# Couples of heads in the wide attentions: another bank for the guard's product, context minima read from PSUM, three projection banks, output products brought forward

## The chip, the cores and the metric

One Trainium2 chip, 8 cores. Two cores share one batch element (512 rows by 128 features); each works through the whole decoder alone and keeps half of the rows at the end. The metric is the device time of the slowest core in microseconds. TensorE is written PE (its weight loads PEld), VectorE DVE, ScalarE ACT, GpSimd POOL.

## The reference

Four layers, each x += attn(norm(x)), x += cross attention(norm(x), context), x += feed-forward(norm(x)). The change touches only the three attentions with heads 64 wide:

```python
# L1_xattn: 16 heads, keys and values from 512 rows AND the 77 context rows
w = jax.nn.softmax(einsum('bhqd,bhkd->bhqk', q * scale, k * scale)); out = (w @ v) @ Wo
# L2_xattn: 8 heads, the same with 512 + 77 keys; rope on one side of the keys
# L3_attn: 16 heads, causal, each core has 256 of the 512 query rows; + b_out
sim = where(causal, mask_value, q @ k.T); out = (softmax(sim - max) @ v) @ w_out.T + b_out
```

## The kernel before

The class `Wide` serves these three stages. Heads go in couples (g = 0, 1, ...: 8 couples in L1_xattn, 4 in L2_xattn, 8 in L3_attn). The method `plan` writes out by hand one list of steps, and every engine walks its own part of this same list in order, so the list sets the order on every queue:

- `pair` (L2120): the projection of q, k or context k ("kc") for a couple; ACT copies the high part (L2138), DVE subtracts for the low part (L2178), POOL copies (L2154, L2156). Couple 0 has three PSUM banks (7, 6, 5) for it, all later ones only bank 7, so a projection waits until DVE has read the one before.
- `v` (L2190): the value projections, in banks 2 to 4 in turn, copied by ACT (L2198).
- `score` (L2216, mask L2219, context L2212): queries by keys, in banks 0 and 1 in turn; DVE takes the negated row maximum (L2241). For the context keys it writes minima into the SBUF tile `max_ctx` (L2235) and a second DVE instruction takes the minimum with the guard so far (L2238).
- `guard` (L2255): PE turns the guard (the value that is subtracted before exp) into a row, in bank 6; ACT copies it to `q_low` (L2265). In a stage with context it waits for L2238 of both heads. From couple 2 on it also waits for all reciprocals of the couple two before it, since the sums stand in bank 6 too.
- `expo` (L2284, L2285, mask L2288): keys by queries, less the guard, in banks 2 and 3; ACT takes exp (L2302); POOL adds the exps over key tiles (L2317 to L2330).
- `value` (L2344): exps by values, two heads side by side, in banks 4 and 5.
- `sum` (L2360, L2364) in bank 6, `invert` (DVE, L2373), `divide` (DVE, L2380) into `o`.

While couple g is in expo, the scores of g+1, the projections of g+2 and the sums of g-1 are spread over its 2 * I slots (I key steps: 5, 5 and 2 in the three stages). A couple ends with `guard` of g+1 and then the last `value` step of g. After the last couple, `output_tensor` multiplies all couples' `o` by the output weights (L2458), tile by tile of rows in banks 0 to 3, and DVE adds to x (L2472). L522 is an idle product that keeps PE running between stages.

Of the kernel before, what the change touches and what calls it, by code (L numbers as in the profile page):

```python
# [19 lines left out]
NC = 77  # L20
# [208 lines left out]
def packs(w):  # L229
# [162 lines left out]
WARM_NORM, WARM_NORM_AGAIN, WARM_FEATURES, WARM_SCORE, WARM_END, WARM_OUT = 8, 8, 2, 2, 8, 3  # L392
WARM_ROPE, WARM_OPERANDS = 8, 4
# [17 lines left out]
    wide=["ctx_ready", "ones_filled", "pair_projected", "ctx_rotated", "values_made", "values_kept", "guard_ready", "sums_made",  # L411
# [6 lines left out]
class Core:  # L418
# [5 lines left out]
    def __init__(self, nc, ctx, dram, layouts):  # L424
# [27 lines left out]
        self.max_ctx = sb("max_ctx", [128, 2, NT])  # L452
# [1513 lines left out]
class Wide:  # L1966
# [21 lines left out]
    def plan(self):  # L1988

        last, I = self.couples - 1, len(self.step_tiles)  # L1990
        scores = lambda g: [("score", 2 * g + part, t) for t in self.score_tiles for part in range(2)] if g <= last else []
# [94 lines left out]
    def pair_bank(self, kind, g):  # L2086
        return self.sub.core.ps[:, (7, 6, 5)[self.kinds.index(kind)] if g == 0 else 7, :]
# [25 lines left out]
    def pair_tensor(self, e, kind, g):  # L2113

        co, s, w = self.sub.core, self.sub.s, self.sub.w
        if g:
            e.wait_ge(s["low"], 2 * self.pair_job(kind, g))
# [63 lines left out]
    def v_bank(self, n):  # L2181
        return self.sub.core.ps[:, 2 + n % 3, :]

    def v_tensor(self, e, t, half, n):

        co, s, w = self.sub.core, self.sub.s, self.sub.w
        if n >= 3:
            e.wait_ge(s["values_kept"], n - 2)
# [11 lines left out]
    def score_tensor(self, e, h, t, n):  # L2200
# [25 lines left out]
    def score_vector(self, e, h, t, n):  # L2226
# [6 lines left out]
        if t == "ctx":  # L2233
            out = co.max_ctx[:, n % 2, :]
            e.tensor_reduce(out, bank[:, 0:self.tiles * 80].rearrange("p (i k) -> p i k", k=80)[:, :, 0:NC], AX.X,  # L2235
                            ALU.max, negate=True).then_inc(s["maximum"], 1)
            e.wait_ge(s["maximum"], n + 1)
            e.tensor_tensor(g, g.bitcast(F32), out, ALU.min).then_inc(s["guard_ready"], 1)  # L2238
# [4 lines left out]
    def guard_tensor(self, e, g):  # L2243

        co, s = self.sub.core, self.sub.s
        if self.ctx:
            e.wait_ge(s["guard_ready"], 2 * g + 2)
        else:
            e.wait_ge(s["maximum"], self.score_count(g))
        if g >= 2:  # L2250
            e.wait_ge(s["inverted"], self.tiles * (g - 1))
        elif g == 1:
            e.wait_ge(s["guarded"], 2)
        for i in range(self.tiles):
            last = e.matmul(co.ps[:, 6, i * 128:i * 128 + 128], co.guard_narrow[:, g % 2, i, :], co.quad("identity_r"),  # L2255
# [3 lines left out]
    def guard_scalar(self, e, g):  # L2259
# [3 lines left out]
        for part in range(2):  # L2263
            row = 64 + 32 * part
            e.activation(co.q_low[64:65, self.q_cols(2 * g + part)], co.ps[row:row + 1, 6, 0:self.nq], ACT.Copy)\  # L2265
                .then_inc(s["guarded"], 1)

    def expo_tensor(self, e, h, i, n):
# [4 lines left out]
        else:  # L2273
            e.wait_ge(s["values_kept"], len(self.halves))
# [59 lines left out]
    def value_tensor(self, e, g, i, n):  # L2334

        co, s = self.sub.core, self.sub.s
        e.wait_ge(s["probs"], 2 * n + 2)
        if i == 0 and g >= 2:
# [43 lines left out]
    def tensor(self, e):  # L2382
# [5 lines left out]
        for step in self.steps:  # L2388
# [13 lines left out]
            elif kind == "sum":  # L2402
                self.sum_tensor(e, step[1])

# [13 lines left out]
    def vector(self, e, link):  # L2418

        s, last = self.sub.s, self.couples - 1  # L2420
        for step in self.steps:
# [3 lines left out]
            elif kind == "score":  # L2425
                self.score_vector(e, step[1], step[2], n)
# [20 lines left out]

    def output_tensor(self, e):
# [5 lines left out]
        for g in range(last + 1):  # L2454
            for i in range(self.tiles):
                if g == last:
                    e.wait_ge(s["weighed"], last + i + 1)
                ins = e.matmul(co.ps[:, i, 0:128], co.o[:, g * N + i * 128:g * N + i * 128 + 128],  # L2458
                               w("wo")[:, g * 128:g * 128 + 128], start=g == 0, stop=g == last and "bo" not in self.sub.at,
                               skip_group_check=True)  # L2460
                if g == last:
                    if "bo" in self.sub.at:
                        ins = e.matmul(co.ps[:, i, 0:128], co.c("ones")[:, 0:128], w("bo"), start=False, stop=True,
                                       skip_group_check=True)
                    ins.then_inc(s["out"], 1)

    def output_vector(self, e, link, into):

        co, s = self.sub.core, self.sub.s
        for i in range(self.tiles):  # L2470
            e.wait_ge(s["out"], i + 1)
            link(e.tensor_tensor(into[:, i, :], into[:, i, :], co.ps[:, i, 0:128], ALU.add))  # L2472
# [702 lines left out]
```

## Time and profile before

| | us |
|---|---|
| median of 3 runs | 915.52 (912.62 to 937.79) |
| the profiled execution | 915.16 |
| its span on core 2, the slowest | 913.3 |
| spans of the 8 cores | 903.4 to 913.3 |
| granted PE clock, mean by core | 0.890 to 0.902 |
| L1_xattn, L2_xattn, L3_attn on core 2 | about 285 to 470, 595 to 698, 717 to 838 |

A clock of 1.00 is 2.4 GHz, and 0.50 is 1.2 GHz; a stretch between has some of both. In the timelines a time is the start from the span's beginning, and the bracket is PE's idle time before the instruction and who ended it.

### The profile page before, as it was taken

How to read it: one execution, taken by the hardware profiler on the slowest of the kernel's cores; microseconds unless marked ns; L12 is line 12 of the kernel's file. 1: busy time of each engine (PE TensorE's matmuls, PEld its weight loads, DVE VectorE, ACT ScalarE, POOL GpSimd, SP SyncE). 2: the span in 40 equal slices, each digit the busy share in tenths (PEclk: the TensorE clock that was granted, in tenths of full speed). 3: DMA queues.
4: the chain of work that ended last, by engine and by line, in shares of the span. 5: the costliest groups of instructions: out<-in, count | busy, mean ns of one | idle time of the engine just before them, and what ended most of it. 6: DMA issues, size and time to landing. Idle time of an engine off the chain costs nothing. (4 is left out here: it accounts for less than half of the span.)

```text
span 913.3 us, 11184 instructions; the slowest of 8 cores (903.4 to 913.3 us)
## 1 busy us (share of the span) xinstructions
PE 783.3 (86%) x3924; PEld 457.5 (50%) x3939; DVE 480.6 (53%) x1056; ACT 387.3 (42%) x709; POOL 240.4 (26%) x334
## 2 busy tenths in 40 slices
PE   1999788889987898899987989878898888789888
PEld 0665435655423444444454546534445465567467
DVE  2545463676716676767545334466654554442443
ACT  1345442453665554444423654444441442321342
POOL 1120000022103385555610000125551253331100
PEclk9799977988999998988999999998999985766789
DMA  5000210020000000000011001000002100002300
GB/s 142 1 1 1 96 36 0 8 86 1 1 1 26 1 0 1 1 0 1 1 41 41 1 13 50 10 1 0 1 1 95 35 1 1 1 1 79 118 1 6
DMA packets 3345, 20.60 MB, mean 23 GB/s; under 512 B 653, under 2 KB 1114, under 8 KB 2522
## 3 DMA queue, kind: packets, MB, share of 16 engines
q1 hardware_dynamic: 3290, 19.89, 6.6%
q8 instruction: 32, 0.52, 0.2%
q14 instruction: 23, 0.19, 0.1%
HBM read 19.75 MB, written 0.13 MB: 22 GB/s over the span
## 5 line engine op out<-in xcount | busy, mean ns | idle before, releaser
L2302 ACT ACTIVATE v<-ps 128x512 f32<-128x512 f32 (+2 forms) x152 | 83.2, 562 | 98.6 <-PE ps L2285 63.2
L2241 DVE TENSOR_REDUCE guard_narrow<-ps 128x1 fp32r<-128x512 f32 (+1 forms) x128 | 80.7, 651 | 84.2 <-PE ps L2216 46.8
L1451 ACT ACTIVATE v<-ps 128x512 f32<-128x512 f32 (+2 forms) x137 | 87.8, 678 | 61.7 <-PE ps L1392 59.5
L2284 PE MATMUL ps<-q_high,k_both 128*128 128x512 f32 (+4 forms) x184 | 91.7, 499 | 3.9 <-issue 2.2
L2330 POOL TENSOR_TENSOR p<-p,v 128x512 f32<-128x512 f32 (+1 forms) x68 | 84.8, 1273 | 6.2 <-ACT v L2302 4.6
L2344 PE MATMUL ps<-v 128*64 128x512 f32 (+5 forms) x368 | 83.4, 556 | 0.1
L1480 DVE TENSOR_REDUCE guard_narrow<-ps 128x2 fp32r<-128x1024 f32 (+4 forms) x68 | 63.4, 970 | 30.4 <-PE ps L1355 29.9
L1392 PE MATMUL ps<-q_units,k_pads 128*128 128x512 f32 (+4 forms) x256 | 74.4, 386 | 2.7 <-ACT v L1451 2.3
L2373 DVE RECIPROCAL sums<-ps 128x128 f32<-128x128 f32 x64 | 59.0, 938 | 30.0 <-PE ps L2360 19.9
L2285 PE MATMUL ps<-q_low,k_high 65*128 65x512 f32 (+4 forms) x184 | 74.3, 404 | 0.0
L522 PE MATMUL ps<-idle,identity_b 128*128 128x512 bf16 x207 | 61.9, 440 | 14.4 <-PEq L1923 4.6
L2216 PE MATMUL ps<-k_both,q_high 128*128 128x512 f32 (+1 forms) x128 | 63.1, 523 | 5.3 <-POOL k_high L2156 4.9
L2284 PEld LDWEIGHTS ps<-q_high,k_both 128*128 128x128 f32 x184 | 43.3, 235 | 41.6 <-issue 28.3
L1392 PEld LDWEIGHTS ps<-q_units,k_pads 128*128 128x128 f32 x256 | 44.5, 202 | 20.6 <-ACT v L1451 18.1
L2216 PEld LDWEIGHTS ps<-k_both,q_high 128*128 128x128 f32 x128 | 30.1, 236 | 35.3 <-DVE guard_narrow L2241 15.2
L2285 PEld LDWEIGHTS ps<-q_low,k_high 65*128 65x128 f32 x184 | 43.0, 234 | 7.8 <-issue 4.9
L1355 PE MATMUL ps<-k_pads,q_units 128*128 128x512 f32 (+3 forms) x128 | 44.6, 450 | 2.5 <-DVE guard_narrow L1480 2.5
L2154 POOL CAST q_high<-q_high 64x512 fp32r<-64x512 f32 (+1 forms) x40 | 20.9, 523 | 97.5 <-ACT q_high L2138 83.6
L1411 PE MATMUL ps<-v,v_narrow 128*32 128x512 f32 (+4 forms) x512 | 44.0, 448 | 0.9 <-ACT v L1451 0.9
L522 PEld LDWEIGHTS ps<-idle,identity_b 128*128 128x128 bf16 x222 | 23.5, 111 | 39.5 <-issue 25.2
L2178 DVE TENSOR_TENSOR k_both<-ps,k_both 64x512 fp32r<-64x512 f32 (+1 forms) x56 | 32.2, 575 | 19.8 <-ACT k_both L2138 18.6
L2255 PE MATMUL ps<-quads,guard_narrow 128*128 128x128 f32 x64 | 14.0, 338 | 31.9 <-DVE guard_narrow L2238 17.0
(381 smaller groups left out, 1396.2 us busy)
## 6 DMA issues: line engine op xcount, KB each, us to landing
v<-in_L_ffn_gate_up SPq DMA_DIRECT2D x1, 2816.0 KB, 16.3
weights_odd<-in_L_ffn SPq DMA_DIRECT2D x1, 2135.0 KB, 9.8
weights_odd<-in_L_attn SPq DMA_DIRECT2D x1, 2113.0 KB, 8.2
weights_odd<-in_L_xattn SPq DMA_DIRECT2D x1, 2050.0 KB, 10.1
weights_odd<-in_L_ffn SPq DMA_DIRECT2D x1, 1540.0 KB, 8.1
weights_odd<-in_L_xattn SPq DMA_DIRECT2D x1, 1359.0 KB, 7.7
weights_odd<-in_L_attn_g SPq DMA_DIRECT2D x1, 912.5 KB, 5.1
weights_even<-in_L_attn_l SPq DMA_DIRECT2D x1, 896.5 KB, 5.2
```

The source lines that it names most:

```text
L522: e.matmul(self.ps[:, bank, :], self.identity_b[:, :], self.idle[:, :], start=True, stop=True, skip_group_check=True)
L1392: last = e.matmul(ps[:, bank, at:at + wide], self.pad(h)[:, kt * 128:kt * 128 + 128], self.q_unit(u)[:, first:first + wide], start=mask is ...
L1451: e.activation(out, src, ACT.Exp, scale=self.scale).then_inc(s["probs"], 1)
L1480: last = e.tensor_reduce(out, source, AX.X, ALU.max, negate=True)
L2216: last = e.matmul(bank[:, 0:m], co.q_high[:, qc + t * 128:qc + t * 128 + 128], co.k_both[:, self.k_cols(h, 0, m)], start=True, stop=self.p ...
L2241: e.tensor_reduce(g[:, t:t + 1], bank[:, 0:m], AX.X, ALU.max, negate=True).then_inc(s["maximum"], 1)
L2284: e.matmul(bank, co.k_both[:, k], co.q_high[:, qc:qc + m], start=True, stop=False, skip_group_check=True)
L2285: last = e.matmul(bank, co.k_high[0:65, k], co.q_low[0:65, qc:qc + m], start=False, stop=mask is None, skip_group_check=True)
L2302: e.activation(self.probs(n)[0:keys, 0:m], co.ps[0:keys, 2 + n % 2, 0:m], ACT.Exp, scale=self.scale)\
L2330: ins = e.tensor_tensor(out[0:keys, :], out[0:keys, :], p[0:keys, 0:self.nq], ALU.add)
L2344: last = e.matmul(co.ps[64 * part:64 * part + 64, 4 + g % 2, first:first + m], co.v[0:self.keys(t), self.v_cols(2 * g + part, t)], self.pr ...
L2373: e.reciprocal(co.sums[:, g % 2, at], co.ps[:, 6, at]).then_inc(s["inverted"], 1)
```

## The change

- `guard_tensor` and `guard_scalar` use bank 1 (a score bank) in place of bank 6. The wait for the reciprocals, and for couple 1 that for the copies, is gone; in their place the first score of a couple's second head waits until the guard before has been copied (`guarded`).
- `score_vector` for the context: L2235 writes its minima into columns 400 on of the score bank itself, `max_ctx` is gone, the second instruction reads them there and now gives `maximum` (the semaphore `guard_ready` is gone).
- `pair_bank`: couple 1 also has banks 7, 6 and 5; its projections wait only for DVE's read of the same kind of couple 0.
- `plan`: the last value projection comes after the first guard, in bank 4; the first expo steps wait for all value copies but it. `divide` of g-1 comes after `guard` of g+1. In the last couple's slots stand `early` steps: output products of all couples but the last two, for row tiles 0 to 2 (18, 6 and 12 of them; each is two PE instructions).
- `output_tensor` does the rest, in banks 0, 1, 7 and 3 for the four row tiles.
- Constants named WARM_SCORE and the like that nothing used are gone.

```diff
-        steps += values + early + [("guard", 0)]
+        steps += values[:-1] + early + [("guard", 0)] + values[-1:]
...
-                slots[places[-1] + 1 if I > 2 else 3].append(("divide", g - 1))
+            if g == last:
+                for n, (c, i) in enumerate(self.early):
+                    slots[1 + n * (2 * I - 1) // len(self.early)].append(("early", c, i))
...
             if g < last:
                 steps.append(("guard", g + 1))
+            if g:
+                steps.append(("divide", g - 1))
             steps.append(("value", g, I - 1))
...
-        return self.sub.core.ps[:, (7, 6, 5)[self.kinds.index(kind)] if g == 0 else 7, :]
+        return self.sub.core.ps[:, (7, 6, 5)[self.kinds.index(kind)] if g <= 1 else 7, :]
...
+        if t == self.score_tiles[0] and h % 2 and h > 1:
+            e.wait_ge(s["guarded"], h - 1)
...
-            out = co.max_ctx[:, n % 2, :]
-            e.tensor_reduce(out, bank[...], AX.X, ALU.max, negate=True).then_inc(s["maximum"], 1)
-            e.wait_ge(s["maximum"], n + 1)
-            e.tensor_tensor(g, g.bitcast(F32), out, ALU.min).then_inc(s["guard_ready"], 1)
+            out = bank[:, 400:400 + self.tiles]
+            link(e.tensor_reduce(out, bank[...], AX.X, ALU.max, negate=True))
+            e.tensor_tensor(g, g.bitcast(F32), out, ALU.min).then_inc(s["maximum"], 1)
...
-        if self.ctx:
-            e.wait_ge(s["guard_ready"], 2 * g + 2)
-        else:
-            e.wait_ge(s["maximum"], self.score_count(g))
-        if g >= 2:
-            e.wait_ge(s["inverted"], self.tiles * (g - 1))
-        elif g == 1:
-            e.wait_ge(s["guarded"], 2)
+        e.wait_ge(s["maximum"], self.score_count(g))
         for i in range(self.tiles):
-            last = e.matmul(co.ps[:, 6, i * 128:i * 128 + 128], ...
+            last = e.matmul(co.ps[:, 1, i * 128:i * 128 + 128], ...
...
+    def early_tensor(self, e, g, i):
+
+        s, last = self.sub.s, self.couples - 1
+        if (g, i) == self.early[0]:
+            e.wait_ge(s["weighed"], last - 1)
+        if (g, i) == (0, 1):
+            e.wait_ge(s["guarded"], self.heads)
+        self.out_product(e, g, i)
```

## Rows read from the trace of the kernel before

**Rows 1.** The page: granted PE clock in 40 equal slices of the span, in tenths

```profile
PEclk9799977988999998988999999998999985766789
```

**Rows 2.** Groups by line, PE: busy us, mean ns; idle before, by releaser

```profile
L2255 PE MATMUL ps<-quads,guard_narrow 128*128 128x128 f32 x64 | 14.0, 338 | 31.9 <-DVE guard_narrow L2238 17.0 <-DVE sums L2373 14.6
```

**Rows 3.** Timeline, L1_xattn, PE: first expo, then guards of couples 1, 2, 6, 7

```profile
309.22 0.47 PE L2284 MATMUL ps<-q_high,k_both 128*128 128x512 f32 x1 [0.95 <-ACT v L2198]
...
323.80 0.66 PE L2255 MATMUL ps<-quads,guard_narrow 128*128 128x128 f32 x4
...
343.56 0.66 PE L2255 MATMUL ps<-quads,guard_narrow 128*128 128x128 f32 x4 [2.26 <-DVE guard_narrow L2238]
...
428.68 0.66 PE L2255 MATMUL ps<-quads,guard_narrow 128*128 128x128 f32 x4 [2.24 <-DVE guard_narrow L2238]
...
447.03 0.66 PE L2255 MATMUL ps<-quads,guard_narrow 128*128 128x128 f32 x4
```

**Rows 4.** Windows: length, busy us by engine (instructions), granted PE clock, DMA

```profile
324.00:344.00 20.00, 17.58 (x74) 8.67 (x73) 15.51 (x23) 9.89 (x18) 15.85 (x17) 1.00 0.00 1
...
429.00:447.00 18.00, 17.89 (x64) 8.87 (x62) 10.34 (x18) 7.15 (x12) 8.88 (x8) 0.81 0.00 0
...
739.00:750.00 11.00, 7.90 (x60) 5.57 (x60) 7.14 (x12) 4.80 (x11) 7.01 (x16) 1.00 0.01 1
...
765.00:781.00 16.00, 13.56 (x58) 9.13 (x58) 6.55 (x12) 4.44 (x10) 5.34 (x12) 0.60 0.00 1
...
821.00:832.00 11.00, 11.00 (x59) 7.93 (x59) 2.32 (x5) 3.99 (x8) 3.34 (x8) 0.50 0.01 2
```

**Rows 5.** Timeline, L1_xattn, DVE and POOL: before guard 0, and before guard 3

```profile
303.16 0.17 DVE L2238 TENSOR_TENSOR guard_narrow<-guard_narrow,max_ctx 128x4 fp32r<-128x4 f32 x1
...
362.12 3.71 POOL L2330 TENSOR_TENSOR p<-p,v 128x512 f32<-128x512 f32 x3
...
362.52 0.90 DVE L2238 TENSOR_TENSOR guard_narrow<-guard_narrow,max_ctx 128x4 fp32r<-128x4 f32 x1
...
364.65 1.21 DVE L2238 TENSOR_TENSOR guard_narrow<-guard_narrow,max_ctx 128x4 fp32r<-128x4 f32 x1
```

**Rows 6.** Timeline, L2_xattn, PE: guards of couples 0, 1, 2, 3

```profile
618.08 1.12 PE L2255 MATMUL ps<-quads,guard_narrow 128*128 128x128 f32 x4 [2.34 <-DVE guard_narrow L2238]
...
638.04 0.66 PE L2255 MATMUL ps<-quads,guard_narrow 128*128 128x128 f32 x4 [1.46 <-DVE guard_narrow L2238]
...
658.41 1.12 PE L2255 MATMUL ps<-quads,guard_narrow 128*128 128x128 f32 x4 [2.13 <-DVE guard_narrow L2238]
...
676.79 0.66 PE L2255 MATMUL ps<-quads,guard_narrow 128*128 128x128 f32 x4
```

**Rows 7.** Timeline, L3_attn: guards of couples 1, 2, 7, and DVE ahead of guard 6

```profile
738.82 0.44 PE L2255 MATMUL ps<-quads,guard_narrow 128*128 128x128 f32 x2
...
749.80 0.41 PE L2255 MATMUL ps<-quads,guard_narrow 128*128 128x128 f32 x2 [2.95 <-DVE sums L2373]
...
803.84 0.69 DVE L2241 TENSOR_REDUCE guard_narrow<-ps 128x1 fp32r<-128x512 f32 x1 [0.31 <-PE ps L2219]
...
806.99 1.77 DVE L2373 RECIPROCAL sums<-ps 128x128 f32<-128x128 f32 x2
...
820.79 0.66 PE L2255 MATMUL ps<-quads,guard_narrow 128*128 128x128 f32 x2 [0.27 <-DVE sums L2373]
```

**Rows 8.** Timeline, ends of L1_xattn and of L3_attn: output products, last divide, additions

```profile
462.07 7.41 PE L2458 MATMUL ps<-weights_odd,o 128*128 128x128 f32 x64
...
466.74 0.29 DVE L2380 TENSOR_TENSOR o<-ps,sums 128x128 f32<-128x128 f32 x1
...
468.85 1.25 DVE L2472 TENSOR_TENSOR x<-x,ps 128x128 f32<-128x128 f32 x4 [1.81 <-PE ps L2458]
...
831.86 3.90 PE L2458 MATMUL ps<-weights_odd,o 128*128 128x128 f32 x30
...
837.12 0.29 DVE L2472 TENSOR_TENSOR x_own<-x_own,ps 128x128 f32<-128x128 f32 x1 [0.61 <-PE ps L2463]
```

More of the change, by code:

```diff
@@ L1990, in plan @@
         last, I = self.couples - 1, len(self.step_tiles)
+        self.early = [(c, i) for c in range(last - 1) for i in range(min(self.tiles, 3))]
         scores = lambda g: [("score", 2 * g + part, t) for t in self.score_tiles for part in range(2)] if g <= last else []
@@ L2115, in pair_tensor @@
         co, s, w = self.sub.core, self.sub.s, self.sub.w
-        if g:
+        if g == 1:
+            e.wait_ge(s["low"], 2 * self.pair_job(kind, 0) + 2)
+        elif g:
             e.wait_ge(s["low"], 2 * self.pair_job(kind, g))
@@ L2233, in score_vector @@
         if t == "ctx":
-            out = co.max_ctx[:, n % 2, :]
-            e.tensor_reduce(out, bank[:, 0:self.tiles * 80].rearrange("p (i k) -> p i k", k=80)[:, :, 0:NC], AX.X,
-                            ALU.max, negate=True).then_inc(s["maximum"], 1)
-            e.wait_ge(s["maximum"], n + 1)
-            e.tensor_tensor(g, g.bitcast(F32), out, ALU.min).then_inc(s["guard_ready"], 1)
+            out = bank[:, 400:400 + self.tiles]
+            link(e.tensor_reduce(out, bank[:, 0:self.tiles * 80].rearrange("p (i k) -> p i k", k=80)[:, :, 0:NC], AX.X,
+                                 ALU.max, negate=True))
+            e.tensor_tensor(g, g.bitcast(F32), out, ALU.min).then_inc(s["maximum"], 1)
         else:
@@ L2264, in guard_scalar @@
             row = 64 + 32 * part
-            e.activation(co.q_low[64:65, self.q_cols(2 * g + part)], co.ps[row:row + 1, 6, 0:self.nq], ACT.Copy)\
+            e.activation(co.q_low[64:65, self.q_cols(2 * g + part)], co.ps[row:row + 1, 1, 0:self.nq], ACT.Copy)\
                 .then_inc(s["guarded"], 1)
@@ L2273, in expo_tensor @@
         else:
[L2274 removed]
+            e.wait_ge(s["values_kept"], len(self.halves) - 1)
         if i == 0:
@@ L2403, in tensor @@
                 self.sum_tensor(e, step[1])
+            elif kind == "early":
+                self.early_tensor(e, step[1], step[2])
     def scalar(self, e):
@@ L2425, in vector @@
             elif kind == "score":
-                self.score_vector(e, step[1], step[2], n)
+                self.score_vector(e, link, step[1], step[2], n)
             elif kind == "invert":
@@ L2446, in gpsimd, with out_bank, out_product @@
                 added += self.expo_gpsimd(e, step[1], step[2], step[3])
+    def out_bank(self, i):
+        return self.sub.core.ps[:, (0, 1, 7, 3)[i], 0:128]
+    def out_product(self, e, g, i):
+        co, w, last = self.sub.core, self.sub.w, self.couples - 1
+        return e.matmul(self.out_bank(i), co.o[:, g * N + i * 128:g * N + i * 128 + 128], w("wo")[:, g * 128:g * 128 + 128],
+                        start=g == 0, stop=g == last and "bo" not in self.sub.at, skip_group_check=True)
+    def early_tensor(self, e, g, i):
[5 more added lines that the diff above has]
+        self.out_product(e, g, i)
     def output_tensor(self, e):
@@ L2453, in output_tensor @@
         e.wait_ge(s["weighed"], last)
-        for g in range(last + 1):
+        for g in range(last):
             for i in range(self.tiles):
[L2456 to L2459, printed above, removed]
-                               skip_group_check=True)
[L2461 to L2465, printed above, removed]
+                if (g, i) not in self.early:
+                    self.out_product(e, g, i)
+        for i in range(self.tiles):
+            e.wait_ge(s["weighed"], last + i + 1)
+            ins = self.out_product(e, last, i)
+            if "bo" in self.sub.at:
+                ins = e.matmul(self.out_bank(i), co.c("ones")[:, 0:128], w("bo"), start=False, stop=True,
+                               skip_group_check=True)
+            ins.then_inc(s["out"], 1)
     def output_vector(self, e, link, into):
```

18 lines of the change are left out of this document (9 added, 9 removed).

## The prediction

> **What bounds the kernel now.** I read in this order: the page (where is PE not at its full clock), the groups of PE by line (which lines have idle time before them), the timeline of PE from guard to guard in the three wide stages, the windows for the granted clock of these couples, and last the DVE and POOL rows just ahead of a guard.
>
> PE is the engine that the wide stages run on: in the windows it is busy most of the time and the others have slack. The page shows its clock high nearly everywhere, but low in slices 33 to 37 (5, 7, 6, 6, 7), which are 753 to 867 us and so mostly L3_attn [rows 1]. The groups name one PE line with much idle time before it: the guard's product, 31.9 us, for DVE each time: 17.0 us for the context minimum L2238 and 14.6 us for the reciprocals L2373 [rows 2]. PE's queue is in order, so all that comes behind the guard waits too.
>
> The timelines give the rhythm. In L1_xattn the guard of couple 1 goes out without a wait, that of couple 2 after 2.26 us; those of couples 3 to 6 wait in the same way, and that of couple 7 does not [rows 3]. In L2_xattn the gaps are 2.34, 1.46 and 2.13 us [rows 6]. In L3_attn the gap is 2.95 us at couple 2, for the reciprocals, and alike at couples 3 to 6 [rows 7].
>
> The idle time is the smaller half of the price. The couple of L1_xattn that began without a wait ran at clock 1.00; the one after the last long gap had 0.81 [rows 4]. In L3_attn the couple between the guards of 738.82 and 749.80 ran at 1.00, the one in 765 to 781, which starts behind a gap, at 0.60 [rows 4, 7]. So a stall is followed by a stretch at 1.2 GHz, and what I count below is guard to guard, with both in it.
>
> **The context minimum (L1_xattn, L2_xattn).** L2238 is an instruction on 4 elements a row. It takes 0.17 us while POOL is idle, and 0.90 and 1.21 us while POOL adds: POOL's three additions from 362.12 take 3.71 us, 1.24 each, so they end near 363.36, 364.60 and 365.83, and the two DVE instructions end at 363.42 and 365.86 [rows 5]. It ends when POOL's current addition does. In the new form one of its inputs is in PSUM. That form of it is not in the trace. Bounds: 0.17 us if only the SBUF inputs make it wait, 1.21 us if it waits as before. I take 0.17, the row nearest in size, because the two ends that meet POOL's say that what stretches it is POOL's traffic in SBUF.
>
> The Trainium skill, page "SBUF — State Buffer", section "Who interferes with whom", says that a two-input VectorE operation competes with GpSimd's reads only if both inputs are in SBUF, and that one with at most one SBUF input does not compete; the rows at 362 us agree for the old form, and no row shows the new one. By that rule the sum is the one below; by the old duration it would be the second rival.
>
> Before guard 3 the order on DVE is reduce, L2238, reciprocal, reduce, L2238. With both at 0.17 the chain ends 0.73 + 1.04 = 1.8 us earlier [rows 5], and of the gap of about 2.2 us some 0.45 us stays, since a reciprocal (1.77 us for two [rows 7]) still lies between. `maximum` now comes after L2238 and not after the reduce, so two scores wait 0.2 us longer; they have slots to spare.
>
> **L1_xattn, couples.** Clean length of a couple: 343.56 - 323.80 - 2.26 = 17.5 us, at clock 1.00 [rows 3, 4]. From 343.56 to 447.03 there are five couples in 103.5 us: four whole ones, clean 70.0, and one without projections. That one took 18.35 us at clock 0.81, so 38% of it, some 6.9 us, was at half clock, and half of that was lost: clean 15.0. The clean sum is 85.0; saved 18.5, and the first gap of 2.26. With 0.45 left at six guards (2.7): **-18.0 us**.
>
> **L2_xattn, couples.** Clean: 658.41 - 638.04 - 2.13 = 18.2 us; the first has no sums (four products of 512 columns, at 2.4 GHz 0.9 us by estimate): 17.3; the third has no projections and is as long as its like, 15.0. Together 50.5 of 58.7 us [rows 6], so 8.2; couple 2's guard keeps about 1.0 us. **-7.2 us**.
>
> **L3_attn, couples.** The guard waits for the last reciprocal because its bank holds the sums. The maxima it really needs are there much earlier: the last reduce ends at 804.53, the reciprocals at 808.76 [rows 7]. In bank 1 it goes as soon as PE comes to it: the whole gap goes. Next late is ACT (the guard's copy) or DVE: it has 7.1 us of work in a couple whose PE work is 10.98 - 2.95 = 8.0 us [rows 4, 7], and reciprocals and divide now run into the next couple, whose first maxima stand behind them. I give 0.3 us for that: 8.3 us a couple. Couple 1's: 11.0 to 8.3, saves 2.7. From 749.80 to 820.79 there are 71.0 us with four whole couples and one without projections (8.0 less 1.0, my estimate for their 1536 columns and the small gaps between): new 4 x 8.3 + 7.0 = 40.2 [rows 7], saves 30.8. The last couple, 820.79 to 831.86, is at clock 0.50, all at 1.2 GHz, in this trace [rows 4], so 11.1 becomes 5.6, before the early products. This holds if PE keeps its full clock. For it: the one couple that started without a long gap kept 1.00 over its 8.0 us of work.
>
> **The early products.** A product is 7.41 / 64 = 0.116 us an instruction [rows 8]. Moved: 36, 12 and 24 instructions, 4.2, 1.4 and 2.8 us, into last couples that have neither scores nor projections ahead. But PE has hardly a gap there, so they push the last sum later by their full length. What they leave is small, since the end is DVE's chain: in L1_xattn the last sum ends at 462.07, the last divide at 467.03, and PE's 64 products cover it until 469.5; the additions end at 470.10 [rows 8]. After: additions directly behind the divide, 467.03 + 1.3 = 468.3, saves 1.8, costs 4.2: **+2.4 us**. L2_xattn: 32 products (3.7 us) are shorter than DVE's 5 us chain already; nothing to save, **+1.4 us**. L3_attn: 831.86 to 837.41, 5.5 us, becomes one chain of two reciprocals and divides (2.4), a product, the bias and an addition, 3.5; saves 2.0, costs 2.8, and the last couple saves 11.1 - 5.6 = 5.5: together -4.7 us. Bounds for the early products: nothing, if small gaps in the last couples take them all in, to their full 8.4 us.
>
> **The rest.** The last value projection behind the first guard: the first expo waited for exactly that copy (0.95 us, the last of it) [rows 3]. Between nothing and 2.5 us (product, its wait and copy); I take **-1.5** in L1_xattn and nothing in the others, where other waits end last. Three projection banks for couple 1: at most the 2.34 us ahead of guard 0 in L2_xattn [rows 6]; DVE's own queue follows, so nothing. `divide` behind the guard: no instruction more; DVE does nothing for the guard in between. The new wait of the second head's first score stands in front of the scores and expos of the same slot; between the guard and that score PE has a value step and the two products of an expo, about as long as ACT's two copies: nothing.
>
> **Sum.** L1_xattn -18.0 + 2.4 - 1.5 = -17.1; L2_xattn -7.2 + 1.4 = -5.8; L3_attn -2.7 - 30.8 - 4.7 = -38.2; together -61.1 us. Against the profiled execution's 915.2 us, which is 0.4 below the median, that is **854 us**.
>
> **Rivals.**
> *The clock of L3_attn stays low.* For it: the page shows it there for 100 us; in 821 to 832 all ran at half clock though the gap before was only 0.27 us at 820.79 [rows 4, 7]; and this stage has many small products. Then a whole couple lasts what one lasts at low clock without its gap: about 13.1 us, the window from 765 to 781 less its gap (16.0 - 2.95). 5 x 13.1 + 11.6 + 11.1 + 3.6 (early, slower) + 4.0 (end) = 95.8 against 98.6 now: 2.8 saved in place of 38.2, 889 us. Half and half gives 872. Against it: each low stretch begins behind a gap. The skill's page "TensorE: Matmul & The Clock Gate", section "A second HAM failure mode: psum-queue depth-cycling", tells of short idle times between groups of products that let the clock swing between its levels though no gap is long; with 0.3 us left in each couple it would be this rival. The couple at 1.00 speaks against it.
> *L2238 stays as long as it is.* Then the gaps of L1_xattn and L2_xattn stay, and 18.0 + 7.2 are not gained: 879 us. For it: no row shows the new form. Against: the ends that meet POOL's.
> *Slower.* The gaps only move: with the guard early, the first expo of the next couple waits for ACT's copy, which stands behind the copies of k and the exps, and PE idles as long as before; the clock too stays as it is. Then only the early products are left, 8.4 us less the 3.8 at the ends: 920 us. It decides if ACT comes to the guard's copy over 2.9 us late in L3_attn and over 1.8 us in the others. ACT is busy 9.9 of 20 and 4.8 of 11 us in these couples [rows 4], so this is unlikely.
>
> **Chances.** Forecast, 840 to 864: 0.58. L3_attn's clock low in part or wholly, 864 to 889: 0.22. L2238 unchanged, 870 to 885: 0.08. Both in part, 889 to 912: 0.05. Slower: 0.03. Better than 840 (early products for nothing, no gap left, the start 2 us better): 0.04. Range 840 to 887. Faster by over 2%, below 897 us: 0.92; within 2%, about what a measurement can tell from no change: 0.06; slower: 0.02.
>
> **What the profile should show.** L2238 near 0.17 us; idle before L2255 from 31.9 to under 5 us, none for L2373; guards 17.5 to 18 us apart in L1_xattn, 8 to 9 in L3_attn, with clock 1.00 there; the last couples longer by 4.2, 1.4 and 2.8 us; PE waiting for `o` at the ends. The prediction is wrong if the clock in L3_attn stays near 0.6, if L2238 stays near 1 us, or if a new wait for ACT's L2265 stands before L2284.

## Result, and the profile of the changed kernel

The changed kernel takes **854.41 us** (median of 4 runs, 850.84 to 863.32), the kernel before beside it 914.07 us (911.46 to 937.79): a ratio of **0.9371**, 95% interval 0.9278 to 0.9464. The forecast was 854 us. The execution profiled took 853.68 us; its slowest core, core 1, has a span of 851.9 us, against 913.3 us for core 2 before. Medians and ranges here and below are over all executions of a kernel; the ratios leave out the disturbed ones, in which some cores ran much longer than the others at a lower clock.

The page, granted PE clock in 40 slices of the span, answers to [rows 1]: the low slices of L3_attn are gone.

```profile
PEclk9789995997999999999998999998899899996899
```

The groups of PE and of DVE by line, as [rows 2]. The guard's line had 31.9 us of idle time before it; 4.2 us are left, all for the context minimum (now L2244), none for the reciprocals (now L2374).

```profile
L2254 PE MATMUL ps<-quads,guard_narrow 128*128 128x128 f32 x64 | 12.5, 309 | 4.2 <-DVE guard_narrow L2244 4.2
...
L2244 DVE TENSOR_TENSOR guard_narrow<-guard_narrow,ps 128x4 fp32r<-128x4 f32 x24 | 3.9, 162 | 0.8
```

The timeline of PE from guard to guard. The first three lines are L1_xattn, couples 1, 2 and 7 [rows 3], the next four L2_xattn [rows 6], the last three L3_attn, couples 1, 2 and 7 [rows 7]. In L1_xattn the guards are 17.8 us apart with 0.32 us of waiting each. L3_attn shows no wait before a guard at all.

```profile
320.49 0.66 PE L2254 MATMUL ps<-quads,guard_narrow 128*128 128x128 f32 x4
338.30 0.66 PE L2254 MATMUL ps<-quads,guard_narrow 128*128 128x128 f32 x4 [0.32 <-DVE guard_narrow L2244]
...
425.08 0.66 PE L2254 MATMUL ps<-quads,guard_narrow 128*128 128x128 f32 x4
...
596.61 1.12 PE L2254 MATMUL ps<-quads,guard_narrow 128*128 128x128 f32 x4 [1.73 <-DVE guard_narrow L2244]
615.30 0.66 PE L2254 MATMUL ps<-quads,guard_narrow 128*128 128x128 f32 x4
634.39 0.66 PE L2254 MATMUL ps<-quads,guard_narrow 128*128 128x128 f32 x4 [0.85 <-DVE guard_narrow L2244]
649.88 0.66 PE L2254 MATMUL ps<-quads,guard_narrow 128*128 128x128 f32 x4
...
712.29 0.44 PE L2254 MATMUL ps<-quads,guard_narrow 128*128 128x128 f32 x2
720.25 0.44 PE L2254 MATMUL ps<-quads,guard_narrow 128*128 128x128 f32 x2
...
762.08 0.44 PE L2254 MATMUL ps<-quads,guard_narrow 128*128 128x128 f32 x2
```

The windows of such couples [rows 4] show the clock at 1.00 in L1_xattn and L3_attn. The one couple below it is couple 0 of L2_xattn: 0.82 from guard 0 to guard 1. Its low part lies at the start, at 0.50 from 594 to 603 and so already before guard 0 goes out at 596.61, in a stretch with two waits for DVE (1.21 us until 593.01, then the 1.73 us that are left before the guard).

```profile
320.50:338.30 17.80, 17.32 (x73) 8.42 (x71) 13.13 (x23) 9.89 (x18) 14.11 (x16) 1.00 0.00 1
...
410.00:425.00 15.00, 14.85 (x63) 7.07 (x61) 9.99 (x18) 7.15 (x12) 10.02 (x9) 1.00 0.00 1
594.00:603.00 9.00, 6.55 (x19) 4.76 (x18) 4.01 (x11) 2.99 (x6) 0.63 (x2) 0.50 0.00 0
...
737.50:746.00 8.50, 7.86 (x62) 5.51 (x58) 6.33 (x12) 4.31 (x11) 5.20 (x13) 1.00 0.01 2
```

Ahead of guard 3 of L1_xattn, on DVE and on POOL [rows 5]: the two minima take 0.16 us each while POOL's three additions run from 354.26 to 357.99.

```profile
354.26 3.73 POOL L2329 TENSOR_TENSOR p<-p,v 128x512 f32<-128x512 f32 x3
...
354.50 0.16 DVE L2244 TENSOR_TENSOR guard_narrow<-guard_narrow,ps 128x4 fp32r<-128x4 f32 x1
354.57 0.95 DVE L2374 RECIPROCAL sums<-ps 128x128 f32<-128x128 f32 x1
355.44 0.42 DVE L2242 TENSOR_REDUCE ps<-ps 128x4 f32<-128x308 f32 x1
355.90 0.16 DVE L2244 TENSOR_TENSOR guard_narrow<-guard_narrow,ps 128x4 fp32r<-128x4 f32 x1
```

The end of L1_xattn [rows 8]. Right behind the last sum PE does the 24 products that were not brought forward and need no wait, then it waits for `o`; the additions stand directly behind the last divide.

```profile
444.02 3.13 PE L2457 MATMUL ps<-weights_odd,o 128*128 128x128 f32 x24
447.85 0.49 PE L2457 MATMUL ps<-weights_odd,o 128*128 128x128 f32 x2 [0.70 <-DVE o L2381]
...
448.91 1.24 DVE L2492 TENSOR_TENSOR x<-x,ps 128x128 f32<-128x128 f32 x4
```

Span for span, the 61.4 us lie here (each term is a difference of landmarks in the two timelines; the head is what comes ahead of the first projections of L1_xattn, the tail what follows L3_attn's additions):

| stretch | before | after | difference | forecast |
|---|---|---|---|---|
| head | 285.70 | 285.24 | -0.5 | 0 |
| L1_xattn, first projections to guard 1 | 38.10 | 35.25 | -2.9 | -1.5 |
| L1_xattn, guard 1 to 7 | 123.23 | 104.59 | -18.6 | -18.0 |
| L1_xattn, guard 7 to last addition | 23.07 | 25.07 | +2.0 | +2.4 |
| on to guard 0 of L2_xattn | 147.98 | 146.46 | -1.5 | 0 |
| L2_xattn, guard 0 to 3 | 58.71 | 53.27 | -5.4 | -7.2 |
| L2_xattn, guard 3 to last addition | 21.16 | 22.27 | +1.1 | +1.4 |
| on to guard 1 of L3_attn | 40.87 | 40.14 | -0.7 | 0 |
| L3_attn, guard 1 to 7 | 81.97 | 49.79 | -32.2 | -33.5 |
| L3_attn, guard 7 to last addition | 16.62 | 13.53 | -3.1 | -4.7 |
| tail | 75.9 | 76.3 | +0.4 | 0 |

The table sets core 2 against core 1, and the cores of one execution differ in these rows. Over all eight, L1_xattn from guard 1 to 7 took 121.80 to 124.68 us before and 104.59 to 104.66 after, L2_xattn from guard 0 to 3 57.90 to 61.60 and 53.09 to 53.31, L3_attn from guard 1 to 7 81.93 to 83.69 and 49.77 to 49.81. The row up to guard 0 of L2_xattn, which no edit touches, took 146.02 to 147.98 and 144.86 to 147.52: its -1.5 is within what cores differ by.

### The profile page after: what moved, and what is told of

Read it like the earlier page. It is cut to its first block and busy times, and to the rows that moved or that the text cites. A ratio compares the mean times of both kernels' runs of the same rounds, so it can differ in the third digit from the quotient of the medians.

```text
span 851.9 us, 11202 instructions; the slowest of 8 cores (846.8 to 851.9 us)
## 1 busy us (share of the span) xinstructions
PE 749.6 (88%) x3939; PEld 433.7 (51%) x3939; DVE 466.3 (55%) x1056; ACT 387.7 (46%) x709; POOL 240.3 (28%) x334
## 5 line engine op out<-in xcount | busy, mean ns | idle before, releaser
L2301 ACT ACTIVATE v<-ps 128x512 f32<-128x512 f32 (+2 forms) x152 | 84.0, 563 | 76.4 <-PE ps L2284 56.0
L2283 PE MATMUL ps<-q_high,k_both 128*128 128x512 f32 (+4 forms) x184 | 81.1, 441 | 1.6 <-issue 1.2
L2345 PE MATMUL ps<-v 128*64 128x512 f32 (+5 forms) x368 | 76.8, 511 | 1.3 <-ACT v L2301 1.2
L520 PE MATMUL ps<-idle,identity_b 128*128 128x512 bf16 x222 | 67.4, 449 | 11.1 <-PEq L1921 4.0
L2374 DVE RECIPROCAL sums<-ps 128x128 f32<-128x128 f32 x64 | 59.0, 939 | 31.9 <-PE ps L2361 17.4
L2284 PE MATMUL ps<-q_low,k_high 65*128 65x512 f32 (+4 forms) x184 | 65.7, 357 | 0.0
L2223 PE MATMUL ps<-k_both,q_high 128*128 128x512 f32 (+1 forms) x128 | 54.8, 456 | 9.8 <-POOL k_high L2161 4.9
L2283 PEld LDWEIGHTS ps<-q_high,k_both 128*128 128x128 f32 x184 | 35.7, 194 | 28.1 <-issue 22.3
L2223 PEld LDWEIGHTS ps<-k_both,q_high 128*128 128x128 f32 x128 | 24.9, 196 | 41.1 <-DVE guard_narrow L2247 22.5
L2183 DVE TENSOR_TENSOR k_both<-ps,k_both 64x512 fp32r<-64x512 f32 (+1 forms) x56 | 32.2, 575 | 16.3 <-ACT k_both L2143 15.1
L2284 PEld LDWEIGHTS ps<-q_low,k_high 65*128 65x128 f32 x184 | 35.4, 192 | 6.3 <-issue 4.1
L1302 POOL TENSOR_SCALAR k_pads<-k_chunks,consts 128x512 fp32r<-128x512 f32 x28 | 18.9, 691 | 65.7 <-ACT k_chunks L1434 63.7
```

The source lines that it names most:

```text
L520: e.matmul(self.ps[:, bank, :], self.identity_b[:, :], self.idle[:, :], start=True, stop=True, skip_group_check=True)
L2223: last = e.matmul(bank[:, 0:m], co.q_high[:, qc + t * 128:qc + t * 128 + 128], co.k_both[:, self.k_cols(h, 0, m)], start=True, stop=self.p ...
L2283: e.matmul(bank, co.k_both[:, k], co.q_high[:, qc:qc + m], start=True, stop=False, skip_group_check=True)
L2284: last = e.matmul(bank, co.k_high[0:65, k], co.q_low[0:65, qc:qc + m], start=False, stop=mask is None, skip_group_check=True)
L2301: e.activation(self.probs(n)[0:keys, 0:m], co.ps[0:keys, 2 + n % 2, 0:m], ACT.Exp, scale=self.scale)\
L2345: last = e.matmul(co.ps[64 * part:64 * part + 64, 4 + g % 2, first:first + m], co.v[0:self.keys(t), self.v_cols(2 * g + part, t)], self.pr ...
```

## The experiments

The first four take the two waits one by one, and separate the gap from the clock. The theory is that of the prediction (each wait costs its stage its gap and the slow clock behind it); the rivals are a clock of L3_attn that is low by itself, and a minimum that stays long for another reason than POOL.

**The guard's bank alone** (the kernel before with these lines; the wait of the second head's score comes with it):

```
-        if g >= 2:
-            e.wait_ge(s["inverted"], self.tiles * (g - 1))
-        elif g == 1:
-            e.wait_ge(s["guarded"], 2)
-            last = e.matmul(co.ps[:, 6, i * 128:i * 128 + 128], ...
+            last = e.matmul(co.ps[:, 1, i * 128:i * 128 + 128], ...
```

> The kernel before with one part of the change: the guard's product in bank 1, without the wait for the reciprocals. The theory of the prediction: all of L3_attn's gain is in this part (couples 33.5 us, last couple back at full clock 5.5 us) and nothing of L1_xattn and L2_xattn, whose guards wait for the context minimum: 914 - 39 = 875 us, guards of L3_attn 8 to 9 us apart at clock 1.00, those of L1_xattn still 20 to 22 apart. Rival: the parts only work together (the new wait for the guard's copy, or a clock that stays low in L3_attn until the early products fill it): above 890 us.

Measured: 880.55 us, the median of 873.50, 873.78, 887.32 and 942.78; ratio 0.9555 (0.9493 to 0.9618). L3_attn from guard 1 to guard 7 takes 49.80 us (735.94 to 785.74), what the whole change has there (49.79). The cross attentions keep their gaps and their cost: by core 121.81 to 125.94 us in L1_xattn and 58.29 to 61.56 in L2_xattn. The two fastest executions, 873.50 and 873.78, are 1.2 to 1.5 us under the forecast of 875; the median is not the number to hold against it.

**The context minimum alone** (the kernel before, minimum in the score bank):

```
-            out = co.max_ctx[:, n % 2, :]
+            out = bank[:, 400:400 + self.tiles]
```

> The kernel before with one part of the change: the context minima written to and read from the score bank; the guard stays in bank 6 with all its waits. Theory: L1_xattn and L2_xattn gain their couples, 18.6 and 5.4 us in the trace after, so about 914 - 24 = 890 us; L3_attn unchanged. Rival (idle time alone, the clock is set by something else): the gaps before these guards, 17 us before, less 4 us after, 901 us. Second rival (the wait for the reciprocals then ends last in these stages too): no gain, 914 us.

Measured: 892.32 us, ratio 0.9756 (0.9711 to 0.9801). L1_xattn takes 104.59 us from guard 1 to 7 (320.35 to 424.94), to the hundredth what the whole change has; L3_attn keeps its stalls (86.16 us from guard 1 to 7). The forecast was 890. A guard and a window of its L3_attn:

```profile
755.02 0.66 PE L2251 MATMUL ps<-quads,guard_narrow 128*128 128x128 f32 x2 [1.92 <-DVE sums L2369]
...
739.50:755.00 15.50, 13.61 (x58) 9.01 (x59) 6.59 (x12) 4.44 (x10) 5.32 (x12) 0.52 0.00 1
```

So the two waits are separate: each edit gives its stages' whole gain, with or without the other.

**The wait kept, the gap filled** (the kernel before, L3_attn only, from couple 2 on):

```
         if g >= 2:
+            if self.pattern == "own":
+                co.keep_warm(e, 12, 0)
             e.wait_ge(s["inverted"], self.tiles * (g - 1))
```

> The kernel before, with 12 idle products of 512 columns (about 2.6 us at full clock) in L3_attn between the wait for the maxima and the wait for the reciprocals, from couple 2 on; they write to score bank 0, which nobody reads then. The waits stay. Theory (the low clock comes from the idle gap): L3_attn keeps 1.00, a couple lasts 8.0 + 3 = 11 us in place of 14.2 on average, the last couple 5.5 less: about 914 - 25 = 889 us. Rival (the clock is low because the stage's products are small and many, whatever the gap): no gain, 914 us or some us more, since the filling then lasts 5 us in a gap of 3.

Measured: 894.83 us, ratio 0.9763 (0.9641 to 0.9886). A guard and a window of L3_attn:

```profile
757.09 0.44 PE L2257 MATMUL ps<-quads,guard_narrow 128*128 128x128 f32 x2 [0.16 <-DVE sums L2375]
...
746.40:757.00 10.60, 10.52 (x70) 6.61 (x70) 6.50 (x11) 4.44 (x10) 5.33 (x12) 1.00 0.00 0
```

The guard still goes out when the reciprocals are done; PE only has idle products to do until then. The couples take 10.7 us at clock 1.00 in place of 13.8 to 16.1 at 0.61 to 0.75 (the four whole couples behind a gap), and the stretch from guard 1 to 7 falls from 81.97 to 62.42 us (735.52 to 797.94). Of the 32.2 us that L3_attn gained between these guards, **19.6 are the clock and 12.6 the gap**. This is the run that tells "PE idles" from "PE is slow because it idled". For L1_xattn no run does that. By its idle times (11.2 us before these guards, 1.6 after) some 9.6 of its 18.6 us would be gap and 9.0 clock, an estimate.

Not every gap is followed by a low clock. On the profiled core of this same kernel, the couple of L1_xattn behind the 2.26 us gap at 337.04 ran at 1.00, the one behind the 2.26 us at 356.79 at 0.85:

```profile
337.10:356.70 19.60, 17.27 (x70) 8.36 (x70) 15.46 (x24) 9.88 (x18) 12.94 (x14) 1.00 0.01 2
356.80:379.20 22.40, 20.17 (x70) 10.11 (x70) 15.58 (x24) 9.88 (x18) 12.96 (x14) 0.85 0.00 1
```

**The old wait put back** (the changed kernel, guard in bank 1):

```
         e.wait_ge(s["maximum"], self.score_count(g))
+        if g >= 2:
+            e.wait_ge(s["inverted"], self.tiles * (g - 1))
```

> The changed kernel with the guard in bank 1, but with the old wait for the reciprocals of the couple two before put back. Theory (it is this wait, not the bank, that costs): L3_attn has its gaps of about 3 us and its low clock again, 854 + 36 = 890 us; L1_xattn and L2_xattn as after. Rival (the bank itself mattered, for example DVE reading bank 6 beside PE's write): 854 us stays.

Measured: 893.62 us, ratio 0.9759 (0.9693 to 0.9824). A guard of L3_attn and the window behind it on core 6, the slowest, then a window of core 1:

```profile
736.99 0.66 PE L2256 MATMUL ps<-quads,guard_narrow 128*128 128x128 f32 x2 [2.74 <-DVE sums L2376]
...
737.00:753.00 16.00, 13.77 (x58) 9.22 (x58) 6.55 (x12) 4.44 (x10) 5.35 (x12) 0.56 0.00 1
...
753.20:769.00 15.80, 13.88 (x59) 9.21 (x59) 6.67 (x12) 4.44 (x10) 5.34 (x12) 0.51 0.00 1
```

From guard 1 to 7: 85.23 us on core 6, 35.4 more than without the wait. Cores 6 and 7 ran part of this stage at a clock of 0.81 that the other cores did not have (see the last section); four of those took 82.37 to 82.45, 32.6 more. One wait, with nothing else changed, brings back stall and low clock; the other bank gives nothing as long as the wait stands.

**The minimum back in SBUF** (the changed kernel; `out = co.max_ctx[:, n % 2, :]`), and the same with **POOL idle**: in L1_xattn and L2_xattn POOL adds 16 columns in place of 512, so this kernel leaves most of the sums of `p` out.

```
-            ins = e.tensor_tensor(out, self.probs(n - 2)[:, 0:self.nq], p[:, 0:self.nq], ALU.add)
+            ins = e.tensor_tensor(out[:, 0:16], self.probs(n - 2)[:, 0:16], p[:, 0:16], ALU.add)
```

> The changed kernel with the context minima back in an SBUF tile, all else as changed. Theory: the second instruction lasts 0.85 us in the median again, the gaps of about 2.2 us and the low clock behind them are back in L1_xattn and L2_xattn: 854 + 24 = 878 us. Rival (with the other parts in place the DVE chain has slack enough, since divide is out of it): within 5 us of the changed kernel.

> The context minima back in an SBUF tile, and POOL's additions of exps in L1_xattn and L2_xattn cut from 512 columns to 16 (the sums of exps are wrong then; POOL fills their tile with ones at the start). Theory (L2244 waits for POOL's reads of SBUF): with its inputs both in SBUF it lasts at most 0.3 us in the median, as next to no addition is in its way, and the guards go out with at most the 0.3 us gap of the changed kernel. Rival (reading the minima just written to SBUF is what takes long): 0.85 us in the median again whatever POOL does.

Measured with the minimum in SBUF: 884.19 us, ratio 0.9656 (0.9627 to 0.9685). DVE and POOL ahead of guard 3 of L1_xattn:

```profile
375.96 3.71 POOL L2330 TENSOR_TENSOR p<-p,v 128x512 f32<-128x512 f32 x3
...
376.17 1.08 DVE L2245 TENSOR_TENSOR guard_narrow<-guard_narrow,max_ctx 128x4 fp32r<-128x4 f32 x1
...
378.49 1.21 DVE L2245 TENSOR_TENSOR guard_narrow<-guard_narrow,max_ctx 128x4 fp32r<-128x4 f32 x1
```

The additions are 1.24 us each and end near 377.20, 378.43 and 379.67; the two minima end at 377.25 and 379.70. Over all 24, the minimum takes 166, 713 and 1228 ns (least, median, most). With POOL idle the same SBUF form takes 166, 166 and 189 ns:

```profile
354.03 0.17 DVE L2245 TENSOR_TENSOR guard_narrow<-guard_narrow,max_ctx 128x4 fp32r<-128x4 f32 x1
```

and L1_xattn takes 104.54 us from guard 1 to 7, L2_xattn 53.46, what the changed kernel has (104.59, 53.27), against 125.86 and 61.62 with POOL at work. Those two differences, 29.6 us, carry the loss of the minimum in SBUF (the profiled executions differ by 26.4 us, 880.11 against 853.68; the head is 3.8 us shorter in this one). The execution with POOL idle took 864.46 us, of which some 12 us lie in excess between the two cross attentions (the last experiment). POOL's traffic is what stretches the SBUF form, and the PSUM form is as short as one with no POOL beside it: **shown** from both sides.

**No early products** (the changed kernel with `self.early = []`), the changed kernel **again** beside it, and a version with a **later divide**: no early products, `divide` of couple g-1 queued on DVE behind the first two maxima of the next couple's scores and not behind the guard, output products of the end tile by tile.

```
+            if g > 1:
+                slots[0].append(("divide", g - 2))
...
-            if g:
+            if g == last:
                 steps.append(("divide", g - 1))
```

> The changed kernel without early output products: all of them at the end again, in the changed banks. Theory (PE is full in the last couples and the end is DVE's chain): the last couples are shorter by 4.2, 1.4 and 2.8 us, the ends longer by 1.8, 0 and 2.0 us: 4.6 us faster than the changed kernel run beside it, about 0.995 of its time. Rival (the early products fill gaps that nothing else fills, and shorten the end for nothing): the changed kernel is 2 to 4 us faster than this.

> The changed kernel once more, as the measure for the kernels beside it on this chip: about 0.935 of the kernel before by both theories.

> As no_early, and two things more: divide of couple g-1 stands on DVE behind the first two maxima of the next couple (except in the last couple), and the output products go row tile by row tile, so that the first additions need not wait for all. Theory (in L3_attn each couple loses 0.41 us because the first maxima stand behind divide): 5 of these gaps go, some 2 us, and the ends lose 0.3 us each: 2 to 3 us faster than no_early. Rival (the gap only moves to the next thing that DVE does late, the reciprocals): no difference to no_early.

Measured, 6 executions each: no early products 859.37 us, ratio 0.9309 (0.9245 to 0.9374); the changed kernel again 862.87 us, 0.939 (0.9337 to 0.9444); later divide **845.58 us, 0.9248 (0.923 to 0.9267)**. The intervals of the first and the last overlap. The fastest executions are 846.59, 852.17 and 844.34 us, so no early products gain 5.6 us and the later divide 2.3 more; forecast were 4.6 and 2 to 3. Without the early products, from the last guard to the last addition: 23.11, 21.21 and 12.59 us in the three stages, against 25.07, 22.27 and 13.53 with them: they cost 2.0, 1.1 and 0.9, together 4.0 us (the last is 0.5 to 1.0 by core), and no stage got shorter for it. The end of L1_xattn without them:

```profile
438.79 7.41 PE L2457 MATMUL ps<-weights_odd,o 128*128 128x128 f32 x64
...
445.57 1.25 DVE L2492 TENSOR_TENSOR x<-x,ps 128x128 f32<-128x128 f32 x4 [1.81 <-PE ps L2457]
```

DVE waits 1.81 us for PE here and not with them; but PE is done with the sums 3.9 us sooner after the last guard (15.08 us against 18.94).

The later divide is about the longer of the two short waits that a couple of L3_attn has left. DVE and PE in a couple of the changed kernel:

```profile
738.63 1.77 DVE L2374 RECIPROCAL sums<-ps 128x128 f32<-128x128 f32 x2
740.43 0.42 DVE L2381 TENSOR_TENSOR o<-ps,sums 128x256 f32<-128x256 f32 x1
740.77 0.74 DVE L2247 TENSOR_REDUCE guard_narrow<-ps 128x1 fp32r<-128x256 f32 x2
...
741.24 0.49 PE L2223 MATMUL ps<-k_both,q_high 128*128 128x512 f32 x1 [0.41 <-DVE guard_narrow L2247]
```

and DVE with the later divide, where the first maxima (L2249 here) go ahead of it:

```profile
732.27 1.77 DVE L2376 RECIPROCAL sums<-ps 128x128 f32<-128x128 f32 x2
733.96 0.69 DVE L2249 TENSOR_REDUCE guard_narrow<-ps 128x1 fp32r<-128x256 f32 x2
734.68 0.42 DVE L2383 TENSOR_TENSOR o<-ps,sums 128x256 f32<-128x256 f32 x1
```

The score no longer waits and the couples are 8.13 us apart in place of 8.63 (723.04, 731.17, 739.28 against 728.88, 737.52, 746.15): 47.22 us from guard 1 to 7, 2.6 less. The output products tile by tile give 0.25 us at the end of L1_xattn (22.86 for 23.11) and nothing in the other two stages (21.19 and 12.59). The stretch up to guard 1 of L3_attn is 2.0 us shorter on the profiled core too (37.86 for 39.88), at a clock of 0.95 for 0.88, and the tail 1.4 longer; what brings these about was not looked into.

**One projection bank for couple 1**, and **the last value projection first** (each the changed kernel with one edit undone):

```
-        ... (7, 6, 5)[self.kinds.index(kind)] if g <= 1 else 7, :]
+        ... (7, 6, 5)[self.kinds.index(kind)] if g == 0 else 7, :]
...
-        steps += values[:-1] + early + [("guard", 0)] + values[-1:]
+        steps += values + early + [("guard", 0)]
```

> The changed kernel with couple 1's projections in bank 7 alone again. Theory: DVE's own queue sets the start of L1_xattn and L2_xattn, so the first guards come at most 1 us later than in the changed kernel in each, the total 0 to 2 us later. Rival (the three banks carry the 2.9 us that the start of L1_xattn gained): guard 1 of L1_xattn 2 us or more later.

> The changed kernel with the last value projection ahead of the first guard again, in bank 4. Theory: first expo of L1_xattn 1.5 us later, of the other two stages under 1 us. Rival (the start's gain comes from the projection banks): no difference in L1_xattn.

Both totals (890.03 us median of two executions, 866.26 in the profiled one; 873.89 in a single one) say little by themselves: from guard 7 of L1_xattn to guard 0 of L2_xattn, which neither edit touches, the profiled cores took 13 and 16 us more than the changed kernel's. Inside L1_xattn the edits can be read, from the first projection of couple 1 to guard 1. On the slowest core that is: before 29.49 us, changed 26.64, one bank 28.79, value first 29.40. But the clock was 0.94 in that stretch on these cores of all but the changed kernel. On the cores that had 1.00 there it is: before 27.74 to 27.78 (seven cores), changed 26.59 to 26.63 (all eight), one bank 27.08 to 27.10 (seven), value first 28.17 to 28.19 (five). One line of the start and one of the end of it, core 0 before and core 0 with one bank:

```profile
289.55 1.02 PE L2120 MATMUL ps<-xt,weights_odd 128*128 128x512 f32 x2
...
317.29 0.66 PE L2255 MATMUL ps<-quads,guard_narrow 128*128 128x128 f32 x4
...
289.71 1.02 PE L2123 MATMUL ps<-xt,weights_odd 128*128 128x512 f32 x2
...
316.79 0.66 PE L2252 MATMUL ps<-quads,guard_narrow 128*128 128x128 f32 x4
```

So at full clock the banks are worth 0.5 us, which is the theory and not the rival; the place of the value projection is worth 1.6, and both edits together 1.15 against the kernel before. With the value first, PE waits twice for ACT's copies of `v` where the changed kernel waits once, 0.29 us; the second is the wait of [rows 3]:

```profile
303.84 1.08 PE L2195 MATMUL ps<-weights_odd,ctx_t 128*77 128x512 f32 x2 [0.68 <-ACT v L2203]
...
306.26 0.49 PE L2283 MATMUL ps<-q_high,k_both 128*128 128x512 f32 x1 [0.95 <-ACT v L2203]
```

In L3_attn value first cost more than the under 1 us of the expectation: from the last addition of L2_xattn to guard 1 of L3_attn it took 40.80 to 44.20 us by core, the changed kernel 40.05 to 40.29. The kernel before, which has the value first too, took 39.40 to 40.87, so another part of the change is needed for that cost; which one, no run shows.

**Value first, again**, to tell an effect of the edit on the untouched stretch from one of the chip.

> The changed kernel with the last value projection ahead of the first guard, as in v_first, once more and with rounds. In v_first the stretch from the last guard of L1_xattn to the first of L2_xattn, which no edit of this case touches, lasted 185 to 188 us on all cores, against 170 to 173 us in the changed kernel, at a granted clock of 0.81. Theory 1: that is a state of the chip or of the execution; then the stretch is back at 170 to 174 us here, and the kernel takes 855 to 862 us, 1 to 3 us over the changed kernel, all of it between the first projections and the guard of couple 1 in L1_xattn. Theory 2: the place of the value projection brings it about; then the stretch is again near 186 us and the time near 873 us.

Measured: 871.2 us (869.57 to 872.92, 4 executions), ratio 0.949 (0.9325 to 0.9655). **Neither theory as it was put.** From the last guard of L1_xattn to the first of L2_xattn the eight cores of one execution took 185.0, 185.5, 171.1, 173.5, 173.5, 171.6, 187.4 and 185.7 us. Windows between 500 and 560 us, first of core 2 (171.1):

```profile
500.00:520.00 20.00, 18.84 (x172) 10.77 (x170) 4.44 (x19) 12.83 (x19) 0.00 (x0) 1.00 0.00 1
...
550.00:552.00 2.00, 2.00 (x22) 1.63 (x21) 0.69 (x1) 0.96 (x2) 0.00 (x0) 1.00 0.00 0
```

then of core 1 (185.5):

```profile
500.00:502.00 2.00, 2.00 (x17) 1.07 (x16) 0.00 (x0) 1.83 (x3) 0.00 (x0) 0.81 0.00 0
500.00:520.00 20.00, 20.00 (x146) 10.85 (x145) 1.94 (x4) 14.03 (x16) 0.00 (x0) 0.81 0.00 1
...
550.00:552.00 2.00, 2.00 (x8) 0.77 (x6) 1.77 (x4) 0.72 (x1) 0.00 (x0) 0.81 0.00 0
```

The same program at 1.00 on one core and at a flat 0.81 on its neighbour. The changed kernel again had it on cores 4 and 5 (863 us, mean clock 0.91, next to 847 to 853 at 0.93 to 0.94), there mainly from 600 to 740 us. The kernel before, beside this run, had cores of 917 to 925 us (mean clock 0.86 to 0.87) next to cores of 898 to 913 (0.89 to 0.91) in five of seven executions; whether that is the same can't be said, as it has no trace. Whether value-first makes it more frequent stays open: cores held back in this way stand in all five of its executions, on two chips, and in six of ten of the changed kernel.

## Why the prediction was right, and where its terms were off

**The reading of the two waits** held. L2238 became 0.161 us (160 to 165 ns over 24), as taken; the bound of 1.21 us is what the SBUF form keeps. The Trainium skill, "SBUF — State Buffer", section "Who interferes with whom", has a two-input VectorE operation compete with GpSimd only with both inputs in SBUF; the three runs agree (0.161 us with one input in PSUM, up to 1.228 with both in SBUF, 0.166 with both and POOL idle).

**Gap and clock counted as one**, guard to guard, is the step that made the sum come out. By the idle time alone L3_attn would have been given five gaps of 2.5 to 3 us, some 14; it gave 32.2, and the filled kernel shows 12.6 of gap and 19.6 of clock.

**L1_xattn couples**, -18.6 against -18.0 (17.2 to 20.1 by core). A clean couple was forecast at 17.5 and is 17.81 - 0.32 = 17.49. The residual gap is 0.32, five times, not 0.45 six times. The couple without projections is 15.5, not 15.0: of its 18.35 us before, some 6.9 were at half clock, but they cost 2.85 us and not the half of them that the prediction took.

**L2_xattn couples**, the term most off in proportion: -5.4 against -7.2. Couple 0 was put at 17.3 us, clean, and took 18.7, since it begins at 0.50. The sum left the gap ahead of guard 0 as it was (2.34 us [rows 6], now 1.73) and still allowed for no low clock around it. The couple without projections, 15.5 for 15.0, is the rest; couple 2's residual of 1.0 is 0.85.

**L3_attn couples**, -32.2 against -33.5. The period is 8.63, not 8.3, for the clean 7.97 of couple 1. One cause was named (first maxima behind reciprocals and divide) and mis-sized: 0.41 us for 0.3. The other was not named: `value` waits 0.23 us for ACT's exps (L2301), which stand behind ACT's copy of k; no couple of L3_attn shows this wait before the change. The later divide takes the 0.41 away and the period falls by 0.50.

**L3_attn end**, -3.1 against -4.7. I took the last couple at half clock, 11.1 us, as 5.6 at full. Without early products it is 7.3 (757.83 to 765.16 in that kernel), 0.98 of which PE waits for POOL's addition; the kernel before, with PE at half clock, shows no such wait. And 6.3 us of work for 11.1 is a factor of 1.75, not 2. The early products' net cost there, +0.8 in the sum, is +0.9 (0.5 to 1.0 by core).

**Early products**, +2.4 and +1.4: measured 2.0 and 1.1 by the kernel without them, +2.0 and +1.1 in the table. Their lower bound, nothing, did not hold.

**The start of L1_xattn**, -2.9 against -1.5. Most of the -2.9 is clock on the one core that the table takes from the kernel before: at full clock the stretch went from 27.76 to 26.60 us, 1.15 less. Undone alone, the value projection's place costs 1.6, as forecast, and the third projection bank, which I put at nothing, 0.5. They don't add: together they gave 1.15, so the forecast of 1.5 was a little too much; that the table shows more than it is luck of the core.

**Clock of L3_attn stays low** was the rival with the largest chance. It fell: 1.00 in all windows of its couples, with 0.64 us of short waits in each from couple 2 on. The section "A second HAM failure mode: psum-queue depth-cycling" of the Trainium skill's "TensorE: Matmul & The Clock Gate" has short idle times between groups swing the clock; waits of 0.2 to 0.4 us did not do so in this stage. **Slower**, with ACT coming late to the guard's copy, fell too: no expo (L2283) of a couple waits for it.

The misses have both signs, and 854 against 854.41 is closer than the steps are: the couples of L2_xattn and L3_attn and the end of L3_attn gave 4.7 us less than forecast, the other rows of the table together 5.0 more, 2.3 of them in rows that no edit touches. That the total is met to half a microsecond is luck; the two main terms, the couples of L1_xattn and L3_attn, are met to 4%.

## What to carry to other kernels

Count a stall of TensorE from landmark to landmark, with the granted clock of what follows, not by its idle time: in L3_attn the clock was over half of it, and idle products in the gap won that half back with the wait still there. When one instruction of one engine has a spread of seven times (166 to 1228 ns), look at which engine's transfer its end coincides with, and move one operand to the other memory. And cost a product moved forward on an engine without gaps at its full length: it pays only if what follows the last sum is bound by it.

## What was not expected of the hardware

A granted clock of a flat 0.81, in windows of 2 us as in those of 20, on some cores of an execution whose other cores have 1.00 in the same stages of the same program: 184 to 188 us for 171 to 174 from the end of L1_xattn's guards to the first of L2_xattn. So it is neither of the two levels, nor a mixture of them that windows of 2 us could show. Where it holds from the end of L1_xattn it reaches from about 460 to 620 us, with stretches at 0.50 in between. It came in pairs of cores (0 and 1, 2 and 3, 4 and 5, 6 and 7), in the changed kernel and in four of its variants; the traces of the kernel before and of its three variants don't have it. It goes far to explain why medians of the same kernel differ by 8.5 us from one session to another (854.41 and 862.87). I found nothing in the program that sets it off.

The 0.81 over the couple without projections of L1_xattn [rows 4] is another thing, a mixture of the two levels:

```profile
430.00:436.00 6.00, 6.00 (x14) 3.71 (x12) 2.53 (x4) 2.37 (x4) 0.24 (x1) 0.50 0.00 0
437.00:447.00 10.00, 9.89 (x42) 4.46 (x40) 7.45 (x13) 3.58 (x6) 7.64 (x8) 1.00 0.00 1
```

It stands in all four kernels that have the 2.24 us gap before guard 6, each time 18.35 or 18.36 us from guard 6 to guard 7, and in none that lacks it (15.5 us).

In the filled kernel 12 idle products ahead of a wait were enough to hold 1.00 through five couples; what is left of the gap there is 0.16 us.
